# Two post-norm layers in one launch: products with unused results in TensorE's waits, the first scores of layer 1 taken into layer 0's epilogue, and a new order of the late weights in the first batches

## What was changed

1. TensorE runs products whose results nobody reads (`keep_running`): 15 of 128x512 before its first wait for input (on a zeroed tile; VectorE does that memset first), 6 in the prologue before the second queries are turned, 8 at the end of layer 0's epilogue, and 8 in the first step of layer 1, in the place where later steps have `rows`.
2. The scores of layer 1's step 0 (with the transposes of its values) are taken from the start of layer 1 into the epilogue (`next_scores`), before the last transposes of layer 0. Their semaphores are handed over.
3. The split of Wo moves on ScalarE from step 4 to step 6 of batch 0. That of Wb moves from step 12 of batch 0 to steps 4 and 5 of batch 1, in two halves, and that of Lb from step 4 to step 9 of batch 1. The loads follow; the input of batch 3 is loaded earlier.
4. GpSimd's stacking of the first queries of a batch waits for one turned tile of queries less (`8 * n - 1 + t`).

```diff
@@ -174,7 +174,7 @@
...
                 wait(eng, q_parts, 2 * n + 1 + t)
-                wait(eng, q_turned, 8 * n)
+                wait(eng, q_turned, 8 * n - 1 + t)
                 eng.tensor_tensor(Qs[t][:, :, 0], rq[:].unsqueeze(2).to_broadcast([P, H, 2, HD]), tq[:].unsqueeze(2).to_broadcast([P, H, 2, HD]),
                                    ALU.add).then_inc(q_hi, 1)
@@ -246,7 +246,9 @@
...
             sp.wait_ge(xs_lo, 2)
             sp.dma_start(xT32[:], xT_in[:, 2]).then_inc(xt_in, 16)
-            sp.wait_ge(w_lo, KT + 2)
+            sp.wait_ge(xs_lo, 3)
+            sp.dma_start(xT32[:], xT_in[:, 3]).then_inc(xt_in, 16)
+            sp.wait_ge(w_lo, KT + 3)
             sp.dma_start(raw[:, 0, 0:D], w_lb).then_inc(raw_in, 16)
@@ -264,11 +266,11 @@
...
                 sp.dma_start(x2T_lo[:, m], x2T[1].bitcast(F32)).then_inc(x2T_stored, 16)
-            sp.wait_ge(w_lo, KT + 3)
+            sp.wait_ge(w_lo, KT + 4)
             for t, src in later:
                 sp.dma_start(t, src).then_inc(later_in, 16)
             sp.wait_ge(later_in, 16 * len(later))
-            batch(0, 1, 3)
+            batch(0, 1, None)
             with sp.Fori(1, B - 3) as m:
                 batch(m, m + 1, m + 3)
@@ -488,7 +490,7 @@
...
             def base(m, t, part):
                 if part == 0:
-                    wait(pe, w_lo, KT + 2)
+                    wait(pe, w_lo, KT + 3)
                     wait(pe, x1_hi, 2 * m + 2)
                     wait(pe, x1_lo, 2 * m + 1 + t)
@@ -630,6 +632,10 @@
...
                     weigh(b, i)
+            def keep_running(times, out, w, x):
+                for _ in range(times):
+                    pe.matmul(out, w, x, start=True, stop=True)
+
             def prologue(n):
@@ -641,6 +647,7 @@
...
                 turn_keys(n, 0, 0)
                 turn_keys(n, 0, 1)
+                keep_running(6, bank[:, SB, :], Wqkv[0][:, 0, 0:P], Wqkv[0][:, 0, 0:D])
                 turn_queries(n, 0, 1)
@@ -648,6 +655,22 @@
...
                     mm = product(pe, out, halves(w, slice(None), kt, tok(c)), (early[:, 0, kt], early[:, 1, kt]), kt == 0, kt == KT - 1)
                 return mm
+
+            def next_scores():
+                wait(pe, k1_parts, 1)
+                wait(pe, vT_copied, 1)
+                for t in range(TT):
+                    mm = pe.transpose(bank[:, 2, tok(t)], vT1[:, tok(t)], ident[:])
+                mm.then_inc(v1_turned, 1)
+                wait(pe, k1_lo, 1)
+                wait(pe, q1_rlo, 2)
+                for h in range(4):
+                    mm = pe.matmul(bank[:, 5, h * P:(h + 1) * P], q32[:, h, 0:P], k32[:, 0:P], start=True, stop=True)
+                mm.then_inc(s1_done, 1)
+                for h in range(4):
+                    mm = product(pe, bank[:, 3 + h // 2, h % 2 * S:(h % 2 + 1) * S], halves(q1, slice(None), h, slice(P, S)), k1)
+                    if h % 2:
+                        mm.then_inc(s1_done, 1)
             def epilogue(m):
@@ -678,9 +701,13 @@
...
                 base(m, 1, 1)
                 lora_up(m, 1)
+                next_scores()
                 turn_x2(m, 0)
                 turn_x2(m, 1)
-
+                keep_running(8, bank[:, 0, :], Wk1[0][:, 0], Wq1[0][:, 0])
+
+            wait(pe, dve_zeroed, 1)
+            keep_running(15, bank[:, TB + 1, :], turned_q[:, 0:P], turned_q[:, P:P + D])
             wait(pe, consts_in, 16 * 3)
             wait(pe, ident_set, 1)
@@ -779,8 +806,9 @@
...
             def split_late(i):
-                dst, src = ((Wo[0][:], raw[:, :, 0:D]), (Wb[0][:], raw[:, :, 0:D]), (Lb[0][:], raw[:, 0, 0:D]))[i]
-                wait(act, raw_in, 16 * i + 16)
+                dst, src, loads = ((Wo[0][:], raw[:, :, 0:D], 1), (Wb[0][:, 0:2], raw[:, 0:2, 0:D], 2), (Wb[0][:, 2:4], raw[:, 2:4, 0:D], 2),
+                                   (Lb[0][:], raw[:, 0, 0:D], 3))[i]
+                wait(act, raw_in, 16 * loads)
                 act.activation(dst, src, ACT.Copy).then_inc(w_hi, 1)
@@ -838,6 +866,8 @@
...
                         if heads:
                             stage_values(n)
+                    if i == 6 and first:
+                        split_late(0)
                     if i == 6:
                         if heads:
@@ -858,12 +888,8 @@
...
                         if tails:
                             weighted(m)
-                    if i == 4 and first:
-                        split_late(0)
-                    if i == 12 and first:
-                        split_late(1)
-                    if i == 4 and second:
-                        split_late(2)
+                    if i in (4, 5, 9) and second:
+                        split_late((4, 5, 9).index(i) + 1)
                     if i == 14:
                         if heads:
@@ -1178,6 +1204,7 @@
...
                 x2_low(m, 1)
+            dve.memset(turned_q[:, 0:P + D].bitcast(F32), 0.0).then_inc(dve_zeroed, 1)
             for k, t in enumerate((c0, c1, c2)):
                 ins = dve.memset(t[:], 0.0)
@@ -1187,7 +1214,7 @@
...
                 wait(dve, w_hi, kt + 1)
                 dve.tensor_tensor(Wqkv[1][:, kt], raw[:, kt], Wqkv[0][:, kt].bitcast(F32), ALU.subtract).then_inc(w_lo, 1)
-            wait(dve, dve_zeroed, 1)
+            wait(dve, dve_zeroed, 2)
             wait(dve, zeroed, 2)
             wait(dve, consts_in, 16 * 3)
@@ -1238,8 +1265,8 @@
...
             def split_late(i):
-                dst, src, hi = ((Wo[1][:], raw[:, :, 0:D], Wo[0][:]), (Wb[1][:], raw[:, :, 0:D], Wb[0][:]),
-                                (Lb[1][:], raw[:, 0, 0:D], Lb[0][:]))[i]
+                dst, src, hi = ((Wo[1][:], raw[:, :, 0:D], Wo[0][:]), (Wb[1][:, 0:2], raw[:, 0:2, 0:D], Wb[0][:, 0:2]),
+                                (Wb[1][:, 2:4], raw[:, 2:4, 0:D], Wb[0][:, 2:4]), (Lb[1][:], raw[:, 0, 0:D], Lb[0][:]))[i]
                 wait(pool, w_hi, KT + i + 1)
                 pool.tensor_tensor(dst, src, hi.bitcast(F32), ALU.subtract).then_inc(w_lo, 1)
@@ -1290,10 +1317,8 @@
...
                         if heads:
                             split_next(n)
-                        if first:
-                            split_late(1)
-                    if i == 4 and second:
-                        split_late(2)
+                    if i in (4, 5, 9) and second:
+                        split_late((4, 5, 9).index(i) + 1)
                     if i == 5 and not heads:
                         split_next_keys()
@@ -1493,9 +1518,7 @@
...
                 pe.wait_ge(k_lo, m + 1)
                 pe.wait_ge(q_lo, 2 * m + 2)
-                first = isinstance(m, int) and m == 0
-                if not first:
-                    pe.wait_ge(pT_lo, 3 * m)
+                pe.wait_ge(pT_lo, 3 * m)
                 for h in range(HG):
                     mm = pe.matmul(bank[:, SQ0, h * P:(h + 1) * P], q32[:, h, 0:P], k32[:, 0:P], start=True, stop=True)
@@ -1547,11 +1570,15 @@
...
             def step(n, b, g, g_rows):
-                scores(n - 1)
+                if not isinstance(n, int) or n >= 2:
+                    scores(n - 1)
                 project(n, b, g)
                 turn(n - 1)
                 if not isinstance(n, int) or n >= 2:
                     rows(n - 2, g_rows)
+                else:
+                    for _ in range(8):
+                        pe.matmul(bank[:, Y0, :], Wk[0][:, 0], Wq[0][:, 0], start=True, stop=True)
                 values(n - 1)
```

More of the change, by code:

```diff
@@ L88, in layer0 @@
         q32, q1, tmp1, k32, k1 = rotated_views(turned_q, rows, weights)
-        vT_copied, k1_parts, q1_parts, k1_rot, q1_rot, k1_hi, q1_rhi, k1_lo, q1_rlo = handed
+        vT_copied, k1_parts, q1_parts, k1_rot, q1_rot, k1_hi, q1_rhi, k1_lo, q1_rlo, v1_turned, s1_done = handed
         V = sb("V", [P, TT, G, VC])
@@ L510, in lora_up @@
                 wait(pe, hwT_lo, m + 1)
-                wait(pe, w_lo, KT + 3)
+                wait(pe, w_lo, KT + 4)
                 product(pe, bank[:, (F1, F2)[t], :], halves(hwT, slice(None), tok(t)), halves(Lb, slice(None)), False, True).then_inc(z_done, 1)
@@ L769, in x2_high @@
             def x2_high(m, t):
-                high(x2T[0], x2_turned, 2 * m + 1 + t, x2_hi, (F1, F2)[t], t, [(x2T_stored, 32 * m), (w_lo, KT + 3)])
+                high(x2T[0], x2_turned, 2 * m + 1 + t, x2_hi, (F1, F2)[t], t, [(x2T_stored, 32 * m), (w_lo, KT + 4)])
             def outputs_high(m, t):
@@ L1397, in attention1 @@
         w_hi, wkv_lo, wq0_lo, wq1_lo, wo_lo = sem("w_hi"), sem("wkv_lo"), sem("wq0_lo"), sem("wq1_lo"), sem("wo_lo")
-        kv_done, q_done, v_turned = sem("kv_done"), sem("q_done"), sem("v_turned")
-        s_done, p_turned, o_done, y_done = sem("s_done"), sem("p_turned"), sem("o_done"), sem("y_done")
-        vT_copied, k_parts, q_parts, k_rot, q_rot, k_hi, q_hi, k_lo, q_lo = handed
+        kv_done, q_done = sem("kv_done"), sem("q_done")
+        p_turned, o_done, y_done = sem("p_turned"), sem("o_done"), sem("y_done")
```

(3 more changed lines are left out.)

## The computation

```python
x = L0_attn_x
x = _layernorm(x + _L0_attn_ref(x, Wq, Wk, Wv, Wo))          # rotary, causal, 32 heads of 16
x = _layernorm(x + _L0_ffn_ref(x, W_base, b_base, W_router, b_router, lora_A, lora_B))
x = _layernorm(x + _L1_attn_ref(x, wq, wk, wv, wo))          # rotary, causal, 32 heads of 128
x = _layernorm(x + _L1_ffn_ref(x, W1, fc1_bias, W2, fc2_bias))
...
base_out = jnp.einsum('bsd,od->bso', x, W_base) + b_base     # in _L0_ffn_ref
weights = sparsemax(jnp.einsum('bsd,ed->bse', x, W_router) + b_router)
h = jnp.einsum('bsd,edr->bser', x, lora_A)
return base_out + jnp.einsum('bser,bse,ero->bso', h, weights, lora_B)
```

## Baseline

| What | Value |
|---|---|
| time, median of 3 (lowest to highest) | 2200.67 us (2200.62 to 2203.39) |
| the profiled execution, its span | 2202.22 us, 2200.4 us |
| TensorE products (PE) busy | 2133.3 us, 97% |
| VectorE, ScalarE, GpSimd busy | 68%, 50%, 37% |
| granted TensorE clock, 15 to 20 / 24 to 26 / 28 to 31 us | 1.00 / 0.51 / 0.52 |
| granted TensorE clock, 52 to 55 / 79 to 83 us | 0.54 / 0.50 |
| granted TensorE clock, 540 to 545 / 545 to 550 / 550 to 555 us | 0.50 / 0.53 / 1.00 |
| PE busy in 40 to 90 us; in 535 to 565 us | 37.9 of 50 us; 21.6 of 30 us |
| ScalarE busy in 70 to 80 us | 10.0 of 10 us |

### Profiler output for the unedited kernel

How to read it: one execution, slowest core, us unless ns; L and a number is a source line. 1 busy time by engine, 2 the same in 40 slices (tenths; PEclk the granted TensorE clock), 3 DMA queues, 4 the chain that set the end, 5 groups by cost and what they waited for, 6 DMA issues and landing times. The chain is left out here.

```text
span 2200.4 us, 45019 instructions
## 1 busy us (share of the span) xinstructions
PE 2133.3 (97%) x14656; PEld 1870.2 (85%) x14656; DVE 1500.1 (68%) x4832; ACT 1093.8 (50%) x2782; POOL 808.3 (37%) x647
## 2 busy tenths in 40 slices
PE   7899999988999999999999999999999999999998
PEld 5677777766899999999999999999999987888886
DVE  4466666665777777777777777778777896333336
ACT  6888877883445434444445445444444443222222
POOL 4544554423434433434335325334344334110011
PEclk9999999999999999999999999999999999999999
DMA  2121001122500000000000001001000001100002
GB/s 91 35 73 49 32 25 39 38 78 106 234 0 20 29 0 19 29 0 19 29 0 19 29 0 41 7 0 48 0 0 19 0 0 29 30 19 29 19 19 76
DMA packets 19834, 73.06 MB, mean 33 GB/s; under 512 B 2625, under 2 KB 3137, under 8 KB 17601
## 3 DMA queue, kind: packets, MB, share of 16 engines
q1 hardware_dynamic: 19776, 72.36, 9.3%
HBM read 55.57 MB, written 16.78 MB: 33 GB/s over the span
## 5 line engine op out<-in xcount | busy, mean ns | idle before, releaser
L1626 ACT ACTIVATE kept_turned_q<-kept_rows 128x512 fp32r<-128x512 f32 x126 | 79.6, 632 | 397.8 <-POOL kept_rows L1430 397.8
L1612 ACT ACTIVATE kept_rows<-kept_rows,a_nmax 128x128 f32<-128x128 f32 (+1 forms) x512 | 227.1, 445 | 63.4 <-DVE a_nmax L1698 62.6
L968 DVE CUSTOM_DVE_ANT_0 kept_weights<-bank,kept_mask 128x256 f32<-128x256 f32 (+1 forms) x512 | 152.0, 353 | 127.8 <-issue 82.2
L1430 POOL TENSOR_TENSOR kept_rows<-kept_rows,kept_weights 128x512 f32<-128x512 f32 x126 | 163.3, 1296 | 190.3 <-DVE kept_weights L49 190.3
L26 PE MATMUL bank<-a_XT_hi,kept_Wq_lo 128*128 (+1 forms) x768 | 214.5, 279 | 0.0
L24 PE MATMUL bank<-a_XT_hi,kept_Wq_hi 128*128 (+1 forms) x768 | 214.4, 279 | 0.0
L25 PE MATMUL bank<-a_XT_lo,kept_Wq_hi 128*128 (+1 forms) x768 | 214.4, 279 | 0.0
L24 PE MATMUL bank<-a_Wo_hi,kept_turned_q 128*128 128x512 f32 x512 | 206.8, 404 | 1.2 <-DVE a_o_lo L1676 1.2
L1808 POOL TENSOR_TENSOR kept_weights<-kept_weights 128x256 f32<-128x256 f32 x63 | 46.5, 737 | 439.5 <-DVE kept_weights L49 439.5
L25 PE MATMUL bank<-a_Wo_lo,kept_turned_q 128*128 128x512 f32 x512 | 201.3, 393 | 0.0
L26 PE MATMUL bank<-a_Wo_hi,a_o_lo 128*128 128x512 f32 x512 | 200.5, 392 | 0.0
(11 more groups left out here) (320 smaller groups left out, 6585.2 us busy)
## 6 DMA issues: line engine op xcount, KB each, us to landing
kept_stage<-w_attn SPq DMA_DIRECT2D x7, 1536.0 KB, 6.1
kept_stage<-w_attn SPq DMA_DIRECT2D x8, 1024.0 KB, 4.9
kept_raw<-w_ffn SPq DMA_DIRECT2D x8, 513.0 KB, 3.5
kept_rows<-xT SPq DMA_DIRECT2D x8, 512.0 KB, 5.9
l_X<-x SPq DMA_DIRECT2D x8, 512.0 KB, 3.8
x<-l_X SPq DMA_DIRECT2D x16, 256.0 KB, 2.0
x2T_hi<-kept_stage SPq DMA_DIRECT2D x8, 512.0 KB, 4.3
x2T_lo<-kept_stage SPq DMA_DIRECT2D x8, 512.0 KB, 5.1
```

The lines of the kernel that those rows point to most:

```text
L968: dve.tensor_tensor_reduce(t, src, msk, -SCALE, BIG, ALU.add, ALU.min, nmax[:, st, j:j + 1]).then_inc(masked, 1)
L1430: eng.tensor_tensor(q32[:, hs, :], q32[:, hs, :], tmp[:, hs, :], ALU.add).then_inc(q_rot, 1)
L1612: act.activation(t, t, ACT.Exp, bias=nmax[:, j:j + 1], scale=-1.0, accum_out=rsum[:, j:j + 1]).then_inc(exp_done, 1)
```

## Expected

TensorE (97% busy) was taken to bound almost the whole kernel; start 2.2, batch 0 about 5, batch 1 minus 0.5 and passage 4.5 sum to about 11 us, so 2189.5 us, range 2184 to 2195.5 us.

## Measured

New time over old: 0.997, so close to no change.

The changed kernel takes 2195.74 us (median of 7, 2192.76 to 2196.57) against 2201.28 us for the kernel before on the same chip (median of 7, 2200.62 to 2203.39): ratio of the two 0.997, 95% interval 0.996 to 0.998. So it is 5.5 us faster, where 11 were forecast; the median lies 0.2 us above the upper end of my range, which was stated against a kernel before of 2200.67 us (a gain of 5.2 us at the least).

The account below looks back on a forecast made before the run.

Parts of the forecast that it names:

- Start: Kernel start to the first queries and prologue: warmed TensorE 1.2 us, held clock 1 us, sum 2.2 us.
- The first half: At kernel start, TensorE once warmed finishes the first queries about 1.2 us sooner.
- The second: Six products of the prologue may hold the clock, at half from 24 to 31 us: taken as 1 us.
- Batch 0: First batch of layer 0: GpSimd 2.2, split of Wb 1.9, less half-speed time 1: about 5 us, before 0.5 lost.
- 2.2 us from GpSimd: In batch 0 the new wait frees GpSimd's stacking, at 47.67 us, about 2.2 us sooner; TensorE waits for its keys.
- 1.9 us from the split of Wb: ScalarE's split of Wb, ahead of TensorE's 2.44 us wait at 79.11 us, leaves batch 0: 1.9 us gained.
- 1 us of clock: In batch 0, less half-speed time behind the two waits, at 59.75 and 79.11 us: 1 us gained.
- 0.5 us lost in batch 1: Batch 1 takes the split back into idle time of both engines, for perhaps 0.5 us lost.
- the two gains before the keys: GpSimd's earlier stacking (2.2 us) and the removed 2.57 us wait behind the split of Wo melt together, not adding up.
- Passage: Layer 0's epilogue to layer 1: 4.6 us of half-speed scores go into the epilogue's 2.9 us waits; gain 4.5 us.
- 0.5 us later transposes: The scores moved into the epilogue push layer 0's last transposes back by about 0.5 us.
- Other side: Rival: other engines pace batch 0, stores delayed, batch 1's norms some 3 us late, clock falls elsewhere: 2202 us; slower 0.02.

Follow-up runs that it names:

- second profile: The changed kernel with nothing altered, run and profiled again in another session beside the kernel before: 2194.27 us, ratio 0.9962.

## Review

### Why the direction was right and the size was almost double

**The main cause of the gain is the new order in batch 0: GpSimd's shorter wait together with the split of Wb that left it. Neither the unused products nor the early scores are needed for most of it.** With the late weights moved and the shorter wait, and neither unused products nor early scores, the kernel took 2197.38 us against 2203.14 us of before in the same session: 5.8 us. With the late weights moved alone, it took 2201.16 against 2202.44 us: 1.3 us. So the shorter wait carries some 4 us: 4.5 us by these two gains, 3.8 us by the two medians as they stand, 4.1 us by the leads at the end of the two profiles. The split of Wb carries 3.4 us by the traces of both kernels (the turn of the lead between 76 and 92 us; it was not taken out by itself), and 2 us of that are lost before it when GpSimd is late. In that stretch GpSimd's stacking sets when the keys of batch 1 can be turned, and letting it start at 45.22 instead of 47.63 us brings them at 57.33 instead of 59.73 us.

**Start (said: 1.2 us from warmed first products and 1 us from six more that may hold the clock, 2.2 in all).** Measured lead at the scores of step 1: 1.6 us in both profiles of the changed kernel. The first half came true: the first real product ran at full speed. The second missed: the granted clock was still half from 24.5 to 31.4 us in the first profile, 24.0 to 30.9 before. The kernels without the 15 first products led there by -0.1 to 0.6 us. In the whole time this gain does not stand clear of the noise: with all unused products taken out the kernel took 2195.77 us, a ratio of 0.9967 to its own kernel before, and the changed kernel 0.997 in one session and 0.9962 in another.

**Batch 0 (said: 2.2 us from GpSimd, 1.9 us from the split of Wb, 1 us of clock, 0.5 us lost in batch 1: 4.5 us).** The mechanism held: GpSimd leads by 2.4 us without the other parts, the split of Wb no longer stands before TensorE's wait (2.44 to 0.64 us), and the late weights and the shorter wait alone led by 4.4 us at 92 us. Batch 1 lost nothing, since the changed kernel's lead was 4.5 us at 92 us and 4.6 us at 160 us. In the whole change, though, batch 0 added only 4.5 - 1.6 = 2.9 us (3.8 us in the second profile). I wrote that the two gains before the keys do not add up; I did not write what the surplus turns into. It became a wait of 4.03 instead of 3.00 us, and behind it TensorE ran at half speed from 55.2 to 62.1 us. With that wait filled with 14 more products the half-speed stretch vanished, and the lead at 92 us was 6.9 us. So the step that failed in batch 0 is the term "1 us of clock": it had the right sign where the split of Wb left (the stretch of 78.6 to 85.5 us is gone) and the wrong one behind the keys, where 2.4 us went.

**Passage (said: 4.5 us; 0.5 us later transposes in it).** Measured: 2.0 us in the first profile (lead 4.6 to 6.6 us), 1.7 in the second, and 1.6 us by the medians with and without the early scores. This term was the most mis-sized. I counted the 4.6 us of half-speed scores that leave the start of layer 1, which is TensorE's own time. The stretch ends behind VectorE: its first work of layer 1 started 2.59 us behind the barrier before and starts 0.50 us behind it now (547.35 - 544.76 and 541.32 - 540.82), 2.1 us sooner. GpSimd's first memset behind the barrier and VectorE's first work, in the kernel before and in the changed one:

```profile
544.76 0.10 POOL L1840 MEMSET kept_mhalf<- 128x4 f32 x1 [4.71 <-POOLq L62]
...
547.35 0.42 DVE L1686 TENSOR_TENSOR kept_turned_q<-bank,kept_turned_q 128x256 fp32r<-128x256 f32 x1 [3.96 <-PE bank L1500]
```

```profile
540.82 0.10 POOL L1867 MEMSET kept_mhalf<- 128x4 f32 x1 [5.34 <-POOLq L62]
...
541.32 0.42 DVE L1713 TENSOR_TENSOR kept_turned_q<-bank,kept_turned_q 128x256 fp32r<-128x256 f32 x1 [1.87 <-ACT kept_turned_q L1634]
```

The values of step 0 start 14.97 instead of 17.64 us behind the barrier, 2.7 us sooner, and the barrier itself lost 0.7 us of lead to the scores put in front of it. Keeping TensorE at full speed through the whole passage, with 8 more products around the barrier, moved the values by 0.6 us only: ScalarE's exponentials of the scores and VectorE's rotations and low halves behind them took up the rest.

**Other side (said: the other engines set batch 0's pace, the moved scores delay the end of layer 0, the moved split of Wb delays batch 1, the clock falls elsewhere, so 2202 us).** Parts of it are real: the scores do delay layer 0's end (0.7 us), and the clock does fall elsewhere (55.2 to 62.1 us, 2.4 us of lead). Together they take 3 us off the gain, not all 11. GpSimd did set the pace before the keys, and that is where its shorter wait paid.

The sum, then: 1.6 + 2.9 + 2.0 = 6.5 us by the profile of after, which with 0.4 us of the steady batches and the later steps is the 6.9 us between the spans (2200.4 and 2193.5); I had said 11.

On the clock, the rows show stretches at 1.00 or 0.50 with a step between, and one kernel that ran at half speed for 6.9 us in one profile and 3.4 us in the other, behind the same 4.0 us wait. The Trainium skill, "TensorE: Matmul & The Clock Gate", section "What's actually happening", says that only a half-rate and a full-rate state are seen, and that the same kernel counts 6, 11 or 14 slow matmuls at its start from run to run. The traces agree on the two states, and show a spread from run to run of the same kind behind a wait in the middle of a kernel.

### What to carry to other kernels

When one engine's wait is removed, ask which engine the work then arrives at: here the gain was kept only where the producer (GpSimd) was released sooner as well, and a single semaphore value that asked for one turned tile too many was worth more (some 4 us) than all unused products together (at most 1.5 us by the medians, and not shown to be above nothing). Unused products paid here where TensorE waited long and had much dependent work behind it (2.4 us of lead for 14 products in the 4 us wait), and not where another engine's chain ended the stretch (0.6 us of 1.7 in the passage). Price a removed stretch of TensorE by the engine that ends it, and take the lead at a few landmarks through the whole timeline: it shows at once where a gain is made and where it is given back.

### What was not expected of the hardware

- The half-speed stretch behind one and the same wait varies by run: 6.9 and 3.4 us after 4.0 us of idle in the changed kernel. In the kernel before and the one without products the clock rose at about 13.8 and 11.5 us though TensorE's work began at 7.83 and 7.84 us. That this is a part of the spread between runs of one kernel (2192.76 to 2196.57 us) is likely but not shown; one profile can't price it.
- 1.63 us of products (6 of 128x512) in the prologue and 2.09 us of them (8) at the end of the epilogue did not keep the clock: it fell at 24.5 and 543.4 us, after idle times of 1.45 and 2.02 us. 12 and 4 of them around the barrier, with 0.30 us idle between, did.
